# Test-time-training chain: another order of VectorE's products and of ScalarE's stores, and the factor on VectorE

## What was changed

VectorE takes the product with `c` and the centred `gzc` ahead of the reciprocal, and the second product behind it; the factor is a `tensor_scalar` on VectorE instead of an activation on ScalarE. ScalarE copies the state into `w_sb` at the head of the step, then makes the root, then copies the bias rows.

```diff
@@ ScalarE
                 def store_state(n, j):
                     act.wait_ge(S["state_ready"], n + 1)
-
                     nc.scalar.activation(w_sb[j % 2][:], state_ps[:, 0:EXT], ACT.Copy).then_inc(S["w_stored"], 1)
+
+                def store_bias(n, j):
+                    act.wait_ge(S["state_ready"], n + 1)
                     nc.scalar.activation(gb[j % 2][RW:D, :], state_ps[RW:D, 32:32 + EXT], ACT.Copy).then_inc(S["b_stored"], 1)
...
                 store_state(0, 0)
+                store_bias(0, 0)
                 with act.Fori(0, NMB // (2 * QUAD)) as i:
                     for jj in range(2 * QUAD):
                         n = i * (2 * QUAD) + jj
+                        act.wait_ge(S["w_stored"], n + 1)
+                        store_state(n, jj)
                         act.wait_ge(S["r2_done"], n + 1)
                         nc.scalar.activation(tiny[:, 1:2], tiny[:, 0:1], ACT.Sqrt).then_inc(S["root_done"], 1)
-                        act.wait_ge(S["prod_done"], n + 1)
-                        act.wait_ge(S["prod2_done"], n + 1)
-                        act.wait_ge(S["root_done"], n + 1)
-                        nc.scalar.activation(tiny[:, 4:5], sums[:, 0:1], ACT.Identity, scale=tiny[:, 1:2],
-                                             bias=sums[:, 2:3]).then_inc(S["factor_done"], 1)
-
-                        store_state(n, jj)
+                        act.wait_ge(S["b_stored"], n + 1)
+                        store_bias(n, jj)
                         keep_zbar(n, jj)
@@ VectorE
                                                op0=ALU.mult, op1=ALU.mult, accum_out=sums[:, 3:4]).then_inc(S["var_done"], 1)
+                        V.scalar_tensor_tensor(out=prod[:, 0:DH], in0=z, scalar=-1.0 / DH, in1=c, op0=ALU.mult, op1=ALU.mult,
+                                               accum_out=sums[:, 2:3]).then_inc(S["prod_done"], 1)
                         dve.wait_ge(S["gz_done"], n + 1)
+                        V.tensor_scalar(gzc, gz, -float(DH), sums[:, 1:2], ALU.mult, ALU.add).then_inc(S["gzc_done"], 1)
+                        dve.wait_ge(S["var_done"], n + 1)
+                        V.reciprocal(tiny[:, 0:1], sums[:, 3:4]).then_inc(S["r2_done"], 1)
                         V.scalar_tensor_tensor(out=prod2[:, 0:DH], in0=gz, scalar=1.0, in1=zs[:, 0:DH], op0=ALU.mult,
                                                op1=ALU.mult, accum_out=sums[:, 0:1]).then_inc(S["prod2_done"], 1)
-                        dve.wait_ge(S["var_done"], n + 1)
-                        V.reciprocal(tiny[:, 0:1], sums[:, 3:4]).then_inc(S["r2_done"], 1)
-                        V.scalar_tensor_tensor(out=prod[:, 0:DH], in0=z, scalar=-1.0 / DH, in1=c, op0=ALU.mult, op1=ALU.mult,
-                                               accum_out=sums[:, 2:3]).then_inc(S["prod_done"], 1)
-                        V.tensor_scalar(gzc, gz, -float(DH), sums[:, 1:2], ALU.mult, ALU.add).then_inc(S["gzc_done"], 1)
...
                         V.tensor_scalar(zr, z, tiny[:, 0:1], tiny[:, 1:2], ALU.mult, ALU.mult).then_inc(S["zr_done"], 1)
+                        dve.wait_ge(S["prod_done"], n + 1)
+                        dve.wait_ge(S["prod2_done"], n + 1)
+                        V.tensor_scalar(tiny[:, 4:5], sums[:, 0:1], tiny[:, 1:2], sums[:, 2:3], ALU.mult,
+                                        ALU.add).then_inc(S["factor_done"], 1)
```

## What the kernel has to compute

```python
def ln_l2_bwd(x, target, g, b, eps=1e-06):
    mu = x.mean(-1, keepdims=True)
    var = jnp.mean((x - mu) ** 2, -1, keepdims=True)
    std = jnp.sqrt(var + eps)
    xhat = (x - mu) / std
    gxh = (g * xhat + b - target) * g
    return (gxh - gxh.mean(-1, keepdims=True) - xhat * (gxh * xhat).mean(-1, keepdims=True)) / std

def step(carry, inp):
    W1c, b1c = carry
    xq, xk, xv, et = inp
    Z1 = xk @ W1c + b1c
    grad = ln_l2_bwd(Z1, xv - xk, gamma, beta)
    attn = jnp.tril(xq @ xk.transpose(0, 1, 3, 2))
    b1_bar = b1c - jnp.tril(et) @ grad
    Z1_bar = xq @ W1c - et * attn @ grad + b1_bar
    last_eta = et[:, :, -1, :, None]
    W1n = W1c - jnp.einsum('bhmd,bhme->bhde', last_eta * xk, grad)
    b1n = b1c - jnp.sum(last_eta * grad, -2, keepdims=True)
    out = xq + layer_norm(Z1_bar, gamma, beta)
    return ((W1n, b1n), out)
```

## Where the time went without the edit

| what | before |
|---|---|
| median of 3 runs | 2066.79 us |
| profiled execution: own time / span | 2067.19 us / 2065.4 us |
| stretch of only chain steps, 1000 to 1300 us: PE, DVE, ACT, POOL busy | 206.20, 225.80, 142.47, 165.92 us of 300 |
| granted TensorE clock in that stretch | 0.50 of full speed |
| L1303 ACTIVATE, the root | x256, mean 203 ns |
| L1307 ACTIVATE, the factor on ScalarE | x256, mean 387 ns |
| L1288 ACTIVATE, the state store | x257, mean 187 ns |
| L177 ACT_TABLE_LOAD (Square, opens the first norm) | x1, mean 1283 ns |
| L865 ACT_TABLE_LOAD (Gelu, product-key loop) | x16, mean 1283 ns |

### Profiler output for the unedited kernel

One profiled execution on the slowest core, in us unless ns is written; L12 is line 12 of the kernel. 1 busy time (PEld: TensorE's weight loads), 2 busy tenths in 40 slices (PEclk: granted clock), 3 DMA queues, 4 the chain that ended last, 5 costly groups with the idle time before them and its releaser, 6 DMA issues. The chain is left out here.

```text
span 2065.4 us, 28623 instructions
## 1 busy us (share of the span) xinstructions
PE 1234.7 (60%) x5840; PEld 709.9 (34%) x5840; DVE 1448.7 (70%) x6916; ACT 770.8 (37%) x2034; POOL 765.6 (37%) x1404
## 2 busy tenths in 40 slices
PE   3729948467776777565566666666676435222222
PEld 1114413123232333223455555555555313111111
DVE  3634425399898989542677777777777534999997
ACT  2311117554546464203244444444444311222221
POOL 1000001077677768400555555555555400111111
PEclk9859969678889788787555555555555556555555
DMA  1002101000000000106000000000000030000000
GB/s 54 1 7 68 58 13 38 24 1 0 1 0 0 1 0 1 54 1 89 1 0 0 0 0 0 0 0 0 0 0 0 1 41 20 0 0 0 0 0 22
DMA packets 73670, 25.57 MB, mean 12 GB/s; under 512 B 55332, under 2 KB 71830, under 8 KB 73158
## 3 DMA queue, kind: packets, MB, share of 16 engines
q1 hardware_dynamic: 73622, 25.06, 5.8%
HBM read 20.86 MB, written 4.19 MB: 12 GB/s over the span
## 5 line engine op out<-in xcount | busy, mean ns | idle before, releaser
L1803 POOL TENSOR_TENSOR ls_qs<-ls_st,ls_qq 128x1024 f32<-128x1024 f32 x96 | 226.0, 2354 | 116.1 <-DVE ls_st L1987 65.5
L1987 DVE TENSOR_TENSOR_SCAN ls_st<-ls_a,ls_carry,ls_b_ps 128x512 f32<-128x512 f32 x192 | 234.6, 1264 | 15.6 <-ACT ls_a L1900 15.6
L1261 PE MATMUL tc_p_ps<-tc_w_sb,tc_kq 128*64 128x17 f32 x1024 | 103.0, 279 | 181.5 <-ACT tc_w_sb L1288 181.5
L1841 PE MATMUL ls_y_ps<-ls_qs,ls_ident 128*128 128x512 f32 x384 | 187.8, 638 | 6.5 <-POOL ls_qs L1803 6.5
L1303 ACT ACTIVATE tc_tiny<-tc_tiny 64x1 f32<-64x1 f32 x256 | 51.9, 203 | 290.2 <-DVE tc_tiny L1385 289.8
L1275 PE MATMUL tc_state_ps<-tc_gb,tc_up 64*64 64x17 f32 x1024 | 153.6, 271 | 0.0
L1261 PEld LDWEIGHTS tc_p_ps<-tc_w_sb,tc_kq 128*64 128x64 f32 x1024 | 75.4, 204 | 209.0 <-ACT tc_w_sb L1288 209.0
L800 POOL TENSOR_TENSOR pk_cand<-pk_top 128x16 f32<-128x16 f32 (+5 forms) x136 | 39.6, 324 | 268.8 <-DVE pk_top L899 268.8
L1900 ACT ACTIVATE ls_a<-ls_a 128x1024 f32<-128x1024 f32 x96 | 100.8, 1055 | 102.6 <-DVE ls_a L1968 85.0
L844 PE MATMUL pk_turn_ps<-pk_ident,pk_gw 128*50 128x128 f32 x16 | 6.1, 382 | 201.5 <-DVE pk_gw L953 201.5
L1275 PEld LDWEIGHTS tc_state_ps<-tc_gb,tc_up 64*64 64x64 f32 x1024 | 125.8, 212 | 0.0
(11 more groups left out here) (430 smaller groups left out, 3480.2 us busy)
## 6 DMA issues: line engine op xcount, KB each, us to landing
moe_w<-in_moe_w SPq DMA_DIRECT2D x34, 192.0 KB, 2.4
turned_scratch<-tp_token SPq DMA_DIRECT2D x8, 256.0 KB, 2.3
l1t_rows<-turned_scratch SPq DMA_DIRECT2D x2, 1024.0 KB, 16.4
emb_ids_i<-in_ids SPq DMA_DIRECT2D x1, 1024.0 KB, 4.2
tp_cos<-in_cos SPq DMA_DIRECT2D x1, 1024.0 KB, 5.6
tp_sin<-in_sin SPq DMA_DIRECT2D x1, 1024.0 KB, 6.9
hidden_scratch<-tf_y SPq DMA_DIRECT2D x2, 512.0 KB, 8.7
tf_tokens<-hidden_scratch SPq DMA_DIRECT2D x2, 512.0 KB, 4.1
```

Source lines behind the costliest of these rows:

```text
L1261: nc.tensor.matmul(p_ps[pb][rows_, 0:EXT], kq[b][:, j, half, :], w_sb[j % 2][:], start=True, stop=False, skip_group_check=True)
L1803: nc.gpsimd.tensor_tensor(qs[n % QS][:], st[n % ST][:], qq[:, 2 * p:2 * p + 2, :], ALU.mult).then_inc(S["qs_ready"], 1)
L1841: mm = nc.tensor.matmul(y_ps[:], ident[:], qs[n % QS][:, j, :], start=False, stop=(p == PAIRS_N - 1 and j == 1))
L1987: V.tensor_tensor_scan(st[n % ST][:, j, :], a_[p][:, j, :], b_ps[:, j, :], carry[:, k % NT, 2 * p + j:2 * p + j + 1], ALU.mult, ALU.add).t ...
```

## Expected

The prediction took the chain as bound by its own latency, 256 steps of about 2.46 us with VectorE's and TensorE's runs in sequence. It summed 2067 + 41 (table loads) + 0 (ordinary steps) = 2108 us, range 2090 to 2128.

## Measured

The edit cost 4.6% of the run time.

| what | before | after |
|---|---|---|
| median | 2066.59 us (4 runs) | 2162.02 us (4 runs, 2161.12 to 2164.31) |
| ratio, 95% interval | | 1.0462 (1.0444 to 1.0481) |
| profiled execution: span | 2065.4 us | 2160.5 us |
| 1000 to 1300 us: PE, DVE, ACT, POOL busy | 206.20, 225.80, 142.47, 165.92 us | 172.54, 212.94, 96.27, 146.94 us |
| granted TensorE clock in that stretch | 0.50 | 0.50 |

The kernel became slower by 95.4 us. The granted clock of the chain did not change. Every engine has fewer busy microseconds in 300, although VectorE has more to do in a step: the chain waits longer. The start times of the z copies over several turns of the loop show where. Turn by turn the distances repeat: seven steps of 2.51 us and one of 5.14 us, where the kernel before has 2.46 us in all eight.

What follows compares the result with a forecast made beforehand.

Steps and rivals of the forecast that it cites:

- the body of the loop would carry two loads a turn, the second one between store and root: ScalarE's loop body, now headed by a Copy: second load puts the root at 2.05 instead of 0.78 us, 41 us in all.
- only the second load counts: ScalarE's loop body: of two table loads a turn, only the one between store and root was charged, 32 x 1.28 us.
- ordinary steps would end between 0.05 us won and 0.1 us lost, nothing in the middle: VectorE, ordinary step: zr near 1.02 instead of 1.12 us, against a 0.1 us factor slot between zr and cr; sum 0.
- the early store just clears the way of the root and wins nothing: ScalarE: state copy ahead of the root fills roughly 0.55 to 0.75 us; no gain, since z waits for the gradient.
- The strongest way to the other side: ScalarE's Copy load serves Sqrt too, or none precedes the root; reordering wins 0.05 us a step, 2054 us; chance of faster 0.07.

## Review

### Why the prediction was right in its direction and wrong in its size

The forecast was 2108 us with a range of 2090 to 2128; the change measured 2162 us against 2067. The main cause is two table loads a turn on the path of the chain, where there was one that cost next to nothing. A table load (ACT_TABLE_LOAD) stands ahead of an activation on ScalarE and takes 1.28 us; a turn of the hardware loop has eight steps. The load of the kernel before ran between two steps and put the root that opens a turn back by 0.05 us, but the step stayed at 2.46 us. The two loads of the changed kernel hold the root, and with it VectorE, for 2.63 us in one step of eight. With a Sqrt added at the head of ScalarE's loop body, so that the table is loaded while ScalarE is idle, the changed kernel took 2079.18 us: 83 of the 95 us are these loads. The other 12 are 0.05 us in each of the 256 steps. With ScalarE's early store alone, and VectorE as before, the kernel took 2141.22 us.

Point by point:

- **That the body of the loop would carry two loads a turn, the second one between store and root: right.** It was read from another loop of the same kernel, headed by a Copy, which had a load of its own for the Copy in each turn, and from a Sqrt that needed a load behind a Square that had just had one. The trace after has 32 and 32 loads. The second one alone is worth 39.9 us: with the first load in idle time and the second on the path the kernel took 2119.03 us, with only one load a turn, in idle time, 2079.18 us. The forecast was 41.
- **That only the second load counts: wrong, and this is the step that failed.** The prediction put one load of 1.28 us on the path and, without a reason given, put the first one at nothing, as if it ran in ScalarE's idle time between two steps, where the only load of the kernel before ran. But the head of the body is now a store that waits for the state. In the changed kernel that wait is the last one written, and the load stands behind it: it begins 0.58 us after the z copy, when the state is ready. With the two waits written in the other order, and nothing else changed, the first load began right behind the step before, and the kernel took 2119.03 us: 43 us less. With the first load in that place from the start, the forecast would have been off by 11 us.
- **That ordinary steps would end between 0.05 us won and 0.1 us lost, nothing in the middle: the range held, the middle did not.** They lost 0.05 us, about 12 us in 256 steps. The mechanism was right: zr, the first product of VectorE that needs the root, starts 0.13 us earlier (forecast 0.10), and the factor takes a slot of VectorE. That slot was taken as 0.1 us and measured 0.18. The two errors partly cancel, which was luck, and the result stayed inside the bounds. These bounds were not carried into the range: 0.1 us lost in 256 steps is 26 us, which gives 2134 us, above the stated 2128. With the factor alone moved to VectorE the kernel took 2110.96 us, 45.8 more than before, and 256 x 0.18 is 46.
- **That the early store just clears the way of the root and wins nothing: right.** With the early store alone, ordinary steps stayed at 2.46 us; in the changed kernel with no load on the path, the early store gave 2079.18 us and the late store 2080.10.
- **The strongest way to the other side, 2054 us, with the loads out of the way and 0.05 us won a step: did not happen in either part.** Without the loads on the path the whole change is still slower than before, 2079 against 2066 us. Of its three parts only the new order of products is faster, and with it alone the kernel took 2060.99 us.

The three parts do not simply add up: alone they measured -5, +46 and +76 us, in sum 117, together +95. With the factor on VectorE (45.8 us), the new order of products gives back 31 us (2110.96 less 2080.10, the latter with both); alone it gives 5. In that run other things end the steps. With the factor on ScalarE, the copy of the bias rows ends 0.09 us behind the gradient in an ordinary step and holds z, so that 0.04 of the 0.13 us are lost; with the factor on VectorE that copy ends 0.6 us ahead of the gradient. The table load, hidden before, delays the root of the step that opens a turn by 0.13 us. Three steps of eight stay above the 2.37 us of the others, in part for a reason that is left open.

### What to carry to other kernels

Before an activation is put at the head of a hardware loop's body, look at what now comes first there: in this kernel the first activation of a body got a table load in every turn, even for a Copy, and the Sqrt or Gelu behind that Copy got a second one. If the body opens with the function whose table it needs, without a wait for the chain in front of it, the load runs in idle time; here one spare Sqrt of a constant column took 83 us off the changed kernel. And a small operation moved from an idle engine to the one that carries the chain costs its slot in every step, however short it is: 387 ns on ScalarE beside the path were cheaper than 180 ns on VectorE in it.

### What the runs showed of the hardware and was not expected

- The place of a table load changed with the order in which the two waits of its activation were written. With the state's wait last, the load began with the state; with it first, the load was over 0.44 us before the state. The difference was 43 us.
- A switch of tables cost the chain about the 1.28 us that the load lasts, and no drain beside it: the step that opens a turn was 2.63 us longer with two loads in it and 1.28 us longer with one.
- A `tensor_scalar` of one column on 64 partitions, with two operands in columns, lasts 255 ns and holds back the next instruction of VectorE for 0.18 us.
